# Twelve chained stages on 8 cores: gamma and beta prepared beforehand, one sum moved to VectorE, memsets moved behind the normalised rows

### Which function is being tuned?

```python
x = x + 0.5 * L0_ffn(layernorm(x))        # stage 0: 8 experts, top 2, own layer norm at the end
x = x + L0_attn(layernorm(x))             # stage 1
x = x + 0.5 * L0_ffn(layernorm(x))        # stage 2: same weights as stage 0
x = x + 0.5 * L1_ffn(layernorm(x))        # stage 3
x = x + L1_attn(layernorm(x))             # stage 4: recurrence with decay (RWKV-6)
x = x + 0.5 * L1_ffn(layernorm(x))        # stage 5
x = x + 0.5 * L2_ffn(layernorm(x))        # stage 6: stack of 6 layers, windowed attention + gated ffn
x = x + L2_attn(layernorm(x))             # stage 7
x = x + 0.5 * L2_ffn(layernorm(x))        # stage 8: as stage 6
x = x + 0.5 * L3_ffn(layernorm(x))        # stage 9: gated experts
x = x + L3_attn(layernorm(x))             # stage 10
x = x + 0.5 * L3_ffn(layernorm(x))        # stage 11

def L0_ffn(tgt, ...):                     # end of stages 0 and 2
    ...
    return (y - mean(y)) * rsqrt(var(y) + 1e-5) * gamma + beta      # y = tgt + tgt2

def L1_ffn(x, ...):                       # stages 3 and 5
    real, imag = x @ cos(theta + theta_noise), x @ sin(phi + phi_noise)
    return sqrt(real * real + imag * imag)
```

### Which lines change?

- Stages 0 and 2, end: the subtraction of the mean is an instruction of its own ahead of the wait for the deviation. The multiplication by the deviation and by gamma are one instruction. Gamma is halved beforehand, beta is halved and added to `chip.x` beforehand, both by GpSimd after the normalised rows have been read from `chip.x`.
- Stages 3 and 5, end: VectorE instead of GpSimd adds the root to `chip.x`.
- Stage 4, entry: GpSimd's memset of the weights waits for the normalised rows.
- Stages 6 and 8, entry: VectorE's memsets of `v_win` and `v` stand behind the normalised rows instead of ahead of them.

```diff
@@ -300,15 +300,22 @@
                 nc.vector.tensor_tensor(norm2[:, of(step), :], squares[:, of(step), 0, :], squares[:, of(step), 1, :], ALU.add)\
                   .then_inc(sig["norm2"], 1)
 
+            def add_root(step):
+                dve.wait_ge(*sig("root", step, 1))
+                nc.vector.tensor_tensor(chip.x[:, of(step), :], norm2[:, of(step), :], chip.x[:, of(step), :], ALU.add).then_inc(sig["x"], 1)
+
             for step in range(min(2, L1_GROUPS)):
                 statistics(step)
-            for step in range(L1_GROUPS + 2):
+            for step in range(L1_GROUPS + 4):
                 if runs(step):
                     normalize(step)
                 if runs(step + 2):
                     statistics(step + 2)
                 if runs(step - 2):
                     add_squares(step - 2)
+                if runs(step - 4):
+                    add_root(step - 4)
+            dve.wait_ge(*sig("x", L1_GROUPS))
 
         @block.scalar
         def _(act):
@@ -340,16 +347,8 @@
                 nc.gpsimd.tensor_tensor(norm.rstd[:, of(step)], norm.var[:, of(step)], chip.minus_half[:, :].to_broadcast([P, T]), ALU.pow)\
                   .then_inc(sig["rstd"], 1)
 
-            def add_root(step):
-                pool.wait_ge(*sig("root", step, 1))
-                nc.gpsimd.tensor_tensor(chip.x[:, of(step), :], norm2[:, of(step), :], chip.x[:, of(step), :], ALU.add).then_inc(sig["x"], 1)
-
-            for step in range(L1_GROUPS + 4):
-                if runs(step):
-                    deviation(step)
-                if runs(step - 4):
-                    add_root(step - 4)
-            pool.wait_ge(*sig("x", L1_GROUPS))
+            for step in range(L1_GROUPS):
+                deviation(step)
 
         @block.tensor
         def _(pe):
@@ -386,11 +385,11 @@
 def moe_signals(gated, chunks):
 
     per = dict(NORM_SIGNALS, logits=1, routed=1, top=1, gap=1, exp_gap=1, h_psum=EXPERTS * chunks,
-               hidden=EXPERTS * chunks, o_psum=EXPERTS, mixed=EXPERTS, x=1 if gated else 2, route_chain=10)
+               hidden=EXPERTS * chunks, o_psum=EXPERTS, mixed=EXPERTS, x=1, route_chain=10)
     if gated:
         per.update(silu=EXPERTS * chunks)
     else:
-        per.update(rwT_psum=1, rwT=1, bias_psum=1, based=1, moments2=1, var2=1, rstd2=1, out_chain=3)
+        per.update(rwT_psum=1, rwT=1, bias_psum=1, based=1, moments2=1, var2=1, rstd2=1, out_chain=3, halved=1, with_beta=1)
     return per
 
 
@@ -452,6 +451,7 @@
             experts.tile.get(name) for name in ("w_up", "w_up2", "w_down", "w_gate", "iota", "b_gate", "b_up", "b_down", "gamma", "beta"))
         if not gated:
             rwT = sb("rwT", [EXPERTS, width])
+            half_gamma, half_beta = sb("half_gamma", [P, D]), sb("half_beta", [P, D])
             stats2, moments2, var2, rstd2 = sb("stats2", [P, T, 6]), sb("moments2", [P, T, 2]), sb("var2", [P, T]), sb("rstd2", [P, T])
         hidden = sb("hidden", [P, 2, chunks, width])
         silu = sb("silu", [P, 2, width]) if gated else None
@@ -641,10 +641,20 @@
                 nc.gpsimd.tensor_tensor(rstd2[:, :], var2[:, :], chip.minus_half[:, :].to_broadcast([P, T]), ALU.pow)\
                   .then_inc(sig["rstd2"], 1)
 
+            def add_beta(step):
+                pool.wait_ge(*loaded("loaded", 1))
+                pool.wait_ge(*sig("xn", step, 1))
+                nc.gpsimd.tensor_scalar(half_gamma[:, :], gamma[:, :], 0.5, None, ALU.mult)
+                nc.gpsimd.tensor_scalar(half_beta[:, :], beta[:, :], 0.5, None, ALU.mult).then_inc(sig["halved"], 1)
+                pool.wait_ge(*sig("halved", step, 1))
+                nc.gpsimd.tensor_tensor(x_of(step), x_of(step), half_beta[:, :].rearrange("p (a d) -> p a d", a=1).to_broadcast([P, T, D]), ALU.add)\
+                  .then_inc(sig["with_beta"], 1)
+
             deviation(0)
             for step in range(steps):
                 ahead(step, deviation)
                 if not gated:
+                    add_beta(step)
                     second_deviation(step)
 
         @block.vector
@@ -754,15 +764,16 @@
                 return out
 
             def finish_mix(step, out):
-                mix, row = mixes[:, step % 2, :, :], [P, T, D]
+                mix = mixes[:, step % 2, :, :]
+                for t in range(T):
+                    ins = nc.vector.tensor_scalar(mix[:, t, :], mix[:, t, :], moments2[:, t, 0:1], None, ALU.subtract)
+                out.apart(ins)
                 dve.wait_ge(*sig("rstd2", step, 1))
-                for t in range(T):
-                    ins = nc.vector.tensor_scalar(mix[:, t, :], mix[:, t, :], moments2[:, t, 0:1], rstd2[:, t:t + 1], ALU.subtract, ALU.mult)
+                dve.wait_ge(*sig("with_beta", step, 1))
+                for t in range(T):
+                    ins = nc.vector.scalar_tensor_tensor(mix[:, t, :], mix[:, t, :], rstd2[:, t:t + 1], half_gamma[:, :], ALU.mult, ALU.mult)
                 out(ins)
-                out(nc.vector.tensor_tensor(mix, mix, gamma[:, :].rearrange("p (a d) -> p a d", a=1).to_broadcast(row), ALU.mult))
-                nc.vector.tensor_tensor(mix, mix, beta[:, :].rearrange("p (a d) -> p a d", a=1).to_broadcast(row), ALU.add).then_inc(sig["x"], 1)
-                dve.wait_ge(*sig("x", step, 1))
-                add_mix(step)
+                nc.vector.tensor_tensor(x_of(step), mix, x_of(step), ALU.add).then_inc(sig["x"], 1)
                 out.done()
 
             statistics(0)
@@ -1909,6 +1920,7 @@
             for s in range(-3, B + 3):
                 body(s)
                 if s == -3:
+                    pool.wait_ge(*sig("xn", 0, 1))
                     nc.gpsimd.memset(weights[:, :, :, :, :], 0.0).then_inc(once["set"], 1)
 
         @block.vector
@@ -2261,16 +2273,16 @@
                 ins.then_inc(att["moments"], 1)
                 dve.wait_ge(*att("moments", 0, 1))
                 nc.vector.tensor_scalar(m.var[:, :], m.moments[:, :, 1], EPS, None, ALU.add).then_inc(att["var"], 1)
+                dve.wait_ge(*att("rstd", 0, 1))
+                for t in range(HALVES):
+                    ins = nc.vector.tensor_scalar(tokens[:, t, :], chip.x[:, t, :], m.moments[:, t, 0:1], m.rstd[:, t:t + 1],
+                                                  ALU.subtract, ALU.mult)
+                ins.then_inc(att["xn"], 1)
                 for h in range(2):
                     nc.vector.memset(v_win[h * REACH:h * REACH + WINDOW, :, 0, :, :], 0.0)
                 ins = nc.vector.memset(v[:, :, :, :, LD:VD], 1.0)
                 ins.then_inc(once["set"], 1)
                 dve.wait_ge(*once("set", 1))
-                dve.wait_ge(*att("rstd", 0, 1))
-                for t in range(HALVES):
-                    ins = nc.vector.tensor_scalar(tokens[:, t, :], chip.x[:, t, :], m.moments[:, t, 0:1], m.rstd[:, t:t + 1],
-                                                  ALU.subtract, ALU.mult)
-                ins.then_inc(att["xn"], 1)
                 dve.wait_ge(chip.once["tables"], DEPTH)
 
         att.ended(1, list(STACK_ENTRY))
```

### What does the profiler show before the change?

How to read it: one execution, slowest core, us unless ns; L and a number is a source line. 1 busy time by engine, 2 the same in 40 slices (tenths; PEclk the granted TensorE clock), 3 DMA queues, 4 the chain that set the end, 5 groups by cost and what they waited for, 6 DMA issues and landing times. The chain is left out here.

```text
span 967.5 us, 26211 instructions; the slowest of 8 cores (951.8 to 967.5 us)
## 1 busy us (share of the span) xinstructions
PE 786.2 (81%) x10828; PEld 603.9 (62%) x10828; DVE 553.7 (57%) x1158; ACT 469.7 (49%) x769; POOL 250.9 (26%) x319
## 2 busy tenths in 40 slices
PE   6776966837999898999978659999998889859768
PEld 5664864714666675767667436666666666648647
DVE  1246232225777776777744446777776767735445
ACT  2323331233666665666642435666665656633342
POOL 0010002214344333343311043333343333300200
PEclk9899897957999999999997968999999999988879
DMA  6233001001142515151116110252524241112100
GB/s 179 68 108 136 1 1 40 3 0 45 41 137 61 156 41 155 41 156 42 46 41 183 59 32 23 55 160 54 155 71 126 60 136 47 41 47 85 35 1 6
DMA packets 35238, 69.47 MB, mean 72 GB/s; under 512 B 8488, under 2 KB 13360, under 8 KB 35120
## 3 DMA queue, kind: packets, MB, share of 16 engines
q1 hardware_dynamic: 35120, 67.80, 24.1%
HBM read 43.68 MB, written 0.13 MB: 45 GB/s over the span
## 5 line engine op out<-in xcount | busy, mean ns | idle before, releaser
L2652 POOL TENSOR_TENSOR stage_halves<-stage_raw,stack_tables 128x1024 f32<-128x1024 f32 x48 | 118.9, 2477 | 225.6 <-ACT stage_raw L2520 225.6
L2723 DVE TENSOR_REDUCE stage_norm<-stage_square 128x16 f32<-128x1024 f32 x48 | 58.0, 1209 | 21.9 <-ACT stage_square L2527 21.9
L2671 POOL TENSOR_TENSOR stage_rstd<-stage_var,minus_half 128x1 f32<-128x1 f32 x24 | 32.5, 1356 | 142.3 <-DVE stage_var L2764 142.3
L2733 DVE TENSOR_REDUCE stage_negmax<-stage_team 128x8 f32<-128x512 f32 x48 | 33.2, 691 | 61.0 <-PE stage_team L2363 61.0
L2343 PE MATMUL stage_wide<-ident,stage_qk 128*128 128x128 f32 x384 | 54.7, 289 | 14.3 <-DVE stage_qk L2695 11.9
L2695 DVE TENSOR_TENSOR stage_qk<-stage_qk,stage_rnorm 128x1024 f32<-128x1024 f32 x48 | 58.8, 1225 | 9.9 <-POOL stage_rnorm L2666 9.6
L2407 PEld LDWEIGHTS stage_team<-ident 128*128 128x128 f32 x416 | 55.9, 195 | 12.0 <-issue 12.0
L2707 DVE TENSOR_TENSOR stage_halves<-stage_raw,stack_tables 128x512 f32<-128x512 f32 x96 | 61.9, 686 | 0.3 <-issue 0.3
L2407 PE MATMUL stage_team<-ident 128*128 128x128 f32 x416 | 60.3, 278 | 0.5 <-issue 0.5
L2716 DVE TENSOR_TENSOR stage_qk<-stage_halves 128x1024 f32<-128x1024 f32 x48 | 58.6, 1220 | 0.7
L2343 PEld LDWEIGHTS stage_wide<-ident,stage_qk 128*128 128x128 f32 x384 | 44.8, 147 | 20.3 <-DVE stage_qk L2695 20.3
(11 more groups left out here) (312 smaller groups left out, 1656.1 us busy)
## 6 DMA issues: line engine op xcount, KB each, us to landing
stage_v_win<-stage_v SPq DMA_DIRECT2D x144, 130.0 KB, 2.4
stack_wq<-in_T_wq SPq DMA_DIRECT2D x12, 512.0 KB, 5.6
stack_wk<-in_T_wk SPq DMA_DIRECT2D x12, 512.0 KB, 7.0
stack_wv<-in_T_wv SPq DMA_DIRECT2D x12, 512.0 KB, 8.6
stack_wo<-in_T_wo SPq DMA_DIRECT2D x12, 512.0 KB, 8.7
stack_w<-in_T_w SPq DMA_DIRECT2D x12, 341.0 KB, 7.8
stage_v_win<-stage_v SPq DMA_DIRECT2D x48, 65.0 KB, 2.1
stack_w<-in_T_w SPq DMA_DIRECT2D x12, 192.0 KB, 7.4
```

The costliest lines, as they stand in the source:

```text
L2652: nc.gpsimd.tensor_tensor(to, heads, cos, ALU.mult).then_inc(att["by_cos"], 1)
L2723: nc.vector.tensor_reduce(norm2[:, n, :], square[:, n, :].rearrange("p (h d) -> p h d", d=LD), AX.X, ALU.add)\
```

### How long did it take before?

| what | value |
|---|---|
| median of 3 runs | 979.9 us (968.58 to 1032.48) |
| profiled execution: time, span of the slowest core | 969.56 us, 967.5 us |
| spans of the 8 cores in it | 951.8 to 967.5 us |
| mean granted TensorE clock of the 8 cores | 0.914 to 0.926 of full speed |
| busy share of the span: PE, DVE, ACT, POOL | 81%, 57%, 49%, 26% |

### What happened to the run time?

| | before | after |
|---|---|---|
| median of 13 runs | 970.47 us (962.04 to 1032.48) | 964.6 us (961.41 to 976.92) |
| span of the slowest core in the profiled execution | 967.5 us | 962.7 us |
| spans of the 8 cores in it | 951.8 to 967.5 us | 945.8 to 962.7 us |

What follows compares the result with a forecast made beforehand. Bound by latency where the change acts: one engine works while others wait at stage borders. 1.8 + 0.6 + 0.8 + 2.8 = 6.0 us; 974 us from the median, 962.6 from the lowest, 968 taken, range 957 to 982 us.

Steps and rivals of the forecast that it cites:

- Stack entries (forecast 2.8 us): Entry of stages 6 and 8: rows 1.6 us earlier, clearing behind them may end last; 1.4 us counted, 2.8 us together.
- Ends of stages 0 and 2 (forecast 1.8 us): End of stages 0 and 2: two VectorE passes leave the chain, 0.9 us each time, 1.8 us in all.
- The feared way to the other side: Stages 0 and 2: GpSimd's new passes slow VectorE's routing, and shifted borders meet a clock granted 1% lower: 984 us.
- Stages 3 and 5 (forecast 0.6 us): End of stages 3 and 5: sum takes VectorE about 0.43 us, GpSimd 0.72 us; 0.3 us each, 0.6 us.
- Stage 4 (forecast 0.8 us): Entry of stage 4: normalising pair falls from 1.44 to 0.60 us without the memset beside it; gain 0.8 us.

### Why was the prediction right, and where its steps were off?

The time came out at 964.6 us, where 968 us was forecast with a range of 957 to 982 us, and the ratio of 0.994 (0.9914 to 0.9965) is the cut of 0.6% (6.0 us) that was forecast. That the time itself came so near is in part luck: the range was 25 us wide for a cut of 6 us, because single runs of the kernel before differ by more than the cut. The main cause of the gain is time cut out of chains at stage borders, where the other engines wait for one: the rows of all cores show these borders shorter by 5.6 us in sum.

Two runs bear on whether this reaches the whole time, told here by the mean span of dies (four cores) whose median granted clock was 0.915 or more. With 8.59 us put in at each of the two stack entries of the kernel before, 17.2 us in all, they took 15.4 +- 0.9 us longer. With only the old order put back at those two entries, 2.0 +- 0.6 us of gain were left of 5.4 +- 0.5. Neither figure is free of the clock. The mean granted clock fell from 0.9211 to 0.9166 with the time put in, and was 0.9239 with the whole change against 0.9204 with the old order put back. Carried to the same clock by the dies of the kernel before (0.53 +- 0.08 us per 0.001 of clock, an estimate), 12.9 +- 0.5 of the 17.2 us arrive, and the old order leaves 1.8 +- 0.4 us of 3.6 +- 0.4. That estimate takes off too much, since the borders lie at a low clock themselves. So it is shown that most of the time at these entries reaches the whole time; how much of the 5.4 us is clock stays open.

**Stack entries (forecast 2.8 us).** The step was that rows could start 1.6 us earlier, and that the clearing behind them might end slightly after ScalarE's copies, so 1.4 us each. The rows did start 1.63 us earlier on every core. But the clearing ended 0.41 us behind the last copy (4.92 against 4.51 us into the entry), and the first projection came 1.22 and 1.17 us earlier: 2.4 us, not 2.8. The mechanism held, the term was 0.4 us too large; the durations to see it stood in the trace of before: the clearing took 2.3 us, where the forecast put about 2 us, and turning and copying only 2.0 us.

**Ends of stages 0 and 2 (forecast 1.8 us).** Both ends became 0.88 us shorter on every core, 1.76 us. Whole stages gave less: in the profiles of all kernels, on cores at a granted clock of 0.915 or more, stage 2 is 0.58 +- 0.14 us shorter with the new code of stages 0 and 2 than without it, stage 0 by 0.46 +- 0.46 us. In the pair of profiles before and after, the heads of the two stages (from the first statistics to those of the sum of the experts) grew, that of stage 2 by 0.53 and that of stage 0 by 0.71 us. The forecast did not look at the heads' spread.

For stage 2 most of it goes with TensorE's clock. Its head begins with 24 fill-in multiplications (products of the identity with itself), and the turning of the normalised rows stands behind them in TensorE's order. Here are the 24 on one core before and one core after (timeline, TensorE alone), each with the row of a window of 5.46 us from their start (busy time of each engine, then the granted clock as a share of full speed, the share of the DMA engines and GB/s):

```profile
97.84 4.47 PE L553 MATMUL stage_h_psum<-ident 128*128 128x128 f32 x24 [0.99 <-PEq L878]
```

```profile
core 5: us, PE busy (x) PEld busy (x) DVE busy (x) ACT busy (x) POOL busy (x), PEclk, DMA share, GB/s
97.84:103.30 5.46, 5.46 (x36) 5.46 (x36) 1.50 (x7) 0.39 (x1) 0.71 (x1) 0.70 0.03 6
```

```profile
98.09 5.46 PE L553 MATMUL stage_h_psum<-ident 128*128 128x128 f32 x24 [0.98 <-PEq L889]
```

```profile
core 2: us, PE busy (x) PEld busy (x) DVE busy (x) ACT busy (x) POOL busy (x), PEclk, DMA share, GB/s
98.09:103.55 5.46, 5.46 (x25) 5.46 (x26) 1.50 (x7) 0.00 (x0) 2.46 (x4) 0.50 0.02 5
```

At 0.50 all the way, the lower of the two levels (1.2 GHz), they take 5.46 us; where the clock rises to the upper level (2.4 GHz) within them, 4.47 us. From the first expert's multiplication on, the head lasts 30.20 to 30.22 us on each of 44 cores at a granted clock of 0.912 or more, in seven profiles, of four kernels with the new code of stages 0 and 2 and three without. So all that differs lies ahead of it, and it follows these 24, with up to 0.32 us more on cores where they took 5.46 us. In the mean of the cores they took 4.92 us before and 5.33 us after, 0.42 of the 0.53 us:

| core | GpSimd's early passes | 24 multiplications, us | head of stage 2, us |
|---|---|---|---|
| before, core 0 | no | 4.43 | 36.93 |
| before, core 6 | no | 5.40 | 37.90 |
| without the part in stages 0 and 2, core 7 | no | 5.46 | 37.96 |
| after, core 6 | yes | 5.15 | 37.65 |
| after, core 2 | yes | 5.46 | 38.28 |
| the part in stages 0 and 2 alone, core 3 | yes | 4.27 | 36.77 |

Over those 44 cores the mean of the 24 is 5.00 +- 0.08 us without that code and 5.22 +- 0.09 us with it; that difference is not clear of the spread from core to core, and long runs also occurred with GpSimd's new passes moved behind the first two experts (5.37 us or more on six of eight cores). For stage 0, whose head also waits for the first weights from memory and spreads over 5 us, the cause of the +0.71 us stays open.

**The feared way to the other side** was that GpSimd's new passes slow VectorE's routing. They do not touch it:

```profile
101.03 5.46 PE L553 MATMUL stage_h_psum<-ident 128*128 128x128 f32 x24 [0.98 <-PEq L889]
...
103.70 0.54 POOL L647 TENSOR_SCALAR stage_half_gamma<-experts_gamma 128x128 f32<-128x128 f32 x1 [0.80 <-DVE stage_xn L682]
104.20 0.53 POOL L648 TENSOR_SCALAR stage_half_beta<-experts_beta 128x128 f32<-128x128 f32 x1
104.81 0.72 POOL L650 TENSOR_TENSOR x_all<-x_all,stage_half_beta 128x256 f32<-128x256 f32 x1
...
108.31 0.17 DVE L692 TENSOR_TENSOR stage_logits<-stage_logits_psum,experts_b_gate 128x16 f32<-128x16 f32 x1 [4.77 <-PE stage_logits_psum L506]
...
109.42 0.16 DVE L701 TENSOR_TENSOR stage_gap<-stage_top 128x2 f32<-128x2 f32 x1
```

In the kernel after GpSimd is through with them at 105.53 us, and the routing starts on VectorE at 108.31 us with durations as before (0.17 us for the logits against 0.18, 0.16 us for the gap in both). Nor did the granted clock fall by 1%: its mean over the 8 cores of the profiled execution was 0.920 before and 0.924 after.

**Stages 3 and 5 (forecast 0.6 us).** 0.35 us each on every core, 0.7 us.

**Stage 4 (forecast 0.8 us).** The step was that the memset slows the normalising pair, and that the stage gains what the pair loses. The pair did fall from 1.44 to 0.60 us when the memset no longer ran beside it. The Trainium skill, SBUF — State Buffer, section "SBUF: two separate sides", has GpSimd share one pair of SBUF ports with a VectorE instruction in a mode that uses two ports, as an exclusive lock: whichever starts first keeps the pair for the whole instruction and the other is blocked. The trace agrees in part: the pair did not end before the memset did, but it ended only 0.14 us after it (154.53 against 154.39 us), where a pair that starts then would need 0.60 us; the profile's spans of GpSimd are rough, and no run here shows the mode of the pair. The gain then came by another way than the one forecast. The next VectorE instruction waits for a load of weights that lands 4.6 us into the stage, before and after, so the earlier rows did not move it. What moved is TensorE's run of 12 fill-in multiplications, which begins behind the turned rows and ended a microsecond too late for the next product; that product starts 0.76 us earlier in the mean of the cores (5.82 instead of 6.58 us into the stage). That 0.76 us is near the forecast 0.8 us is chance: the step that failed is that the stage takes over what the pair gains, without the load and the fill-in run that stand behind it. The whole stage is 1.30 +- 0.28 us shorter in the profiles on cores at a granted clock of 0.915 or more; the part beyond 0.76 us goes with the duration of that product's row, 1.83 us before and 1.48 us after in the mean, which varies with the clock (1.02 to 1.92 us in kernels with the same instructions). It can't be put down to the change: in the run that changed only stages 0 and 2, the old stage 4 took 43.74 us in the mean of the six cores at 0.912 or more, and the new one 44.15 us in the kernel after.

**What stays open.** The borders add up to 1.76 + 0.7 + 0.76 + 2.4 = 5.6 us, and the time fell by 5.8 us (3.4 to 8.3). The shares of the parts in the whole time are less certain. Undoing the stack part cost 3.4 +- 0.8 us, or 1.8 +- 0.6 us carried to the same clock, where its entries show 2.4. The part in stages 0 and 2 alone gained 1.9 +- 0.7 us (1.8 +- 0.4 us at the same clock). The change without that part gained 3.7 +- 1.2 us on one occasion and 6.0 +- 0.4 us on another, where the borders left in give 3.9; at the same clock it is 2.7 +- 0.7 and 3.6 +- 0.5 us, and the whole change has 3.6 +- 0.4. So whether this part still pays on top of the others was not settled. In every profile with it the first statistics of the kernel stand 0.15 us later (6.35 instead of 6.20 us into the span), for a reason that was not looked for. How much of the higher mean clock after (0.9239 against 0.9206) follows from the shorter borders, and how much differs from one occasion to another, was not separated.

### What carries over to other kernels?

Where all engines wait for one chain, price each link from its row, and move what the chain doesn't need (clearing, tables, constants) behind the link that others wait for; then ask whether the moved work now ends last: here it took back 0.4 of 1.6 us. Look for fill-in work and loads that stand ahead of the next consumer, since they decide whether an earlier link helps: in stage 4 a load hid the earlier rows, and there was a gain only because a fill-in run moved with them. Judge small changes by the borders' rows on all cores, which here repeat to 0.02 us, and check how much of it reaches the whole time by putting in a multiple of the cut. Compare whole times only with the clock beside them: here the kernel after had a mean clock 0.0033 higher, and by the estimate above that alone stands for 1.8 of 5.4 us.

### What did the runs show of the hardware?

The same 24 multiplications of 128x128 took between 4.27 and 5.46 us, by where in them the granted clock rose; where it stands ahead of the next consumer in TensorE's order, such a fill-in run sets the head of a stage, and its length changes by up to 1.2 us from core to core and run to run. A normalising pair with both operations took 0.60 us, the subtraction alone 0.47 us, and GpSimd's power beside that subtraction 0.73 us instead of 0.69 to 0.71 us, so the overlap at the ends of stages 0 and 2 cost almost nothing, while a memset of 128x1536 on GpSimd went with 1.44 us for the normalising pair, more than double.
